# Recommendation tower on one core: one-hot lookups moved ahead of most transposes in each half pair

### What is the reference?

```python
e = jnp.stack([tbl_0[ids[:, 0]], ..., tbl_25[ids[:, 25]]], axis=1)
combined = jnp.concatenate([dense[:, None, :], e], axis=1)        # 2048 x 27 x 128
inter = jnp.einsum('bnd,bmd->bnm', combined, combined)[:, TRIU_I, TRIU_J]
h = jnp.concatenate([dense, inter, dense], axis=1)
h = jnp.maximum(h @ W_top1 + b_top1, 0.0)                         # 607 -> 512
h = jnp.maximum(h @ W_top2 + b_top2, 0.0)                         # 512 -> 256
y = h @ W_top3
```

### What was edited?

In each half pair both lookup uses come first and second, each followed by one group of transposes, with the pieces of a layer between them; transpose groups three to five follow. ScalarE's order of copies and relus is changed to match. The last pair loses its own order (`LAST_USES`).

```diff
-    USES = (("T", 0, 0), ("A", 0), ("T", 0, 1), ("T", 0, 2), ("T", 0, 3), ("A", 1), ("T", 0, 4),
-            ("T", 1, 0), ("B", 0), ("T", 1, 1), ("T", 1, 2), ("T", 1, 3), ("B", 1), ("T", 1, 4))
-    LAST_USES = USES[:11] + (("B", 1), ("T", 1, 3), ("T", 1, 4))
+    USES = (("A", 0), ("T", 0, 0), ("A", 1), ("T", 0, 1), ("T", 0, 2), ("T", 0, 3), ("T", 0, 4),
+            ("B", 0), ("T", 1, 0), ("B", 1), ("T", 1, 1), ("T", 1, 2), ("T", 1, 3), ("T", 1, 4))
...
@@ ScalarE @@
-                transposes(0, 0, i)
...
                 looked_up(("A", 0), i)
+                transposes(0, 0, i)
+                looked_up(("A", 1), i)
                 transposes(0, 1, i)
                 transposes(0, 2, i)
-                transposes(0, 3, i)
-                looked_up(("A", 1), i)
-                transposes(0, 4, i)
                 if from_pair(i, 2):
                     relu2(i - 2)
+                transposes(0, 3, i)
+                transposes(0, 4, i)
...
+                looked_up(("B", 0), i)
                 transposes(1, 0, i)
-                looked_up(("B", 0), i)
-                transposes(1, 1, i)
-                transposes(1, 2, i)
                 if from_pair(i, 1):
                     relu1(i - 1, 0)
+                looked_up(("B", 1), i)
+                transposes(1, 1, i)
+                if from_pair(i, 1):
+                    relu1(i - 1, 1)
+                transposes(1, 2, i)
+                transposes(1, 3, i)
                 if final(i):
-                    looked_up(("B", 1), i)
-                    relu1(i - 1, 1)
-                    transposes(1, 3, i)
                     split_dense(i)
                     split_pairs(i, 0)
-                    transposes(1, 4, i)
-                    for u in (1, 3):
-                        gram(i, 1, u)
+                transposes(1, 4, i)
+                if not final(i):
+                    split_dense(i)
+                for u in (1, 3):
+                    gram(i, 1, u)
...
@@ TensorE @@
             def pair(i):
+                lookups(("A", 0), i)
                 transposes(0, 0, i)
-                lookups(("A", 0), i)
-                transposes(0, 1, i)
-                transposes(0, 2, i)
                 if from_pair(i, 2):
                     layer2(i - 2, 0)
-                transposes(0, 3, i)
                 lookups(("A", 1), i)
-                transposes(0, 4, i)
+                transposes(0, 1, i)
                 if from_pair(i, 2):
                     layer2(i - 2, 1)
+                transposes(0, 2, i)
+                transposes(0, 3, i)
+                transposes(0, 4, i)
                 gram(i, 0)
                 if from_pair(i, 2):
                     layer3(i - 2)
+                lookups(("B", 0), i)
                 transposes(1, 0, i)
-                lookups(("B", 0), i)
+                if from_pair(i, 1):
+                    layer1(i - 1, 0)
+                    layer1(i - 1, 1)
+                lookups(("B", 1), i)
                 transposes(1, 1, i)
                 if from_pair(i, 1):
-                    layer1(i - 1, 0)
-                transposes(1, 2, i)
-                if from_pair(i, 1):
-                    layer1(i - 1, 1)
-                if final(i):
-                    lookups(("B", 1), i)
                     layer1(i - 1, 2)
                     layer1(i - 1, 3)
-                    transposes(1, 3, i)
-                    transposes(1, 4, i)
-                else:
-                    transposes(1, 3, i)
-                    lookups(("B", 1), i)
-                    if from_pair(i, 1):
-                        layer1(i - 1, 2)
-                    transposes(1, 4, i)
-                    if from_pair(i, 1):
-                        layer1(i - 1, 3)
+                transposes(1, 2, i)
+                transposes(1, 3, i)
+                transposes(1, 4, i)
                 gram(i, 1)
```

More of the change, by code:

```diff
@@ L90, in dlrm_tower_kernel @@
     assert PRO % 2 == 0 and STEADY % 2 == 0
-    def last_pair(i):
-        return isinstance(i, int) and i == PAIRS - 1
     def place(use, i):
@@ L97, in place @@
             return use[1], use[1]
-        p = (LAST_USES if last_pair(i) else USES).index(use)
+        p = USES.index(use)
         return p % 2, PRO + STEADY * i + p
@@ L639, in pair @@
                     act.wait_ge(s_w2, 64)
+                looked_up(("B", 0), i)
                 transposes(1, 0, i)
-                looked_up(("B", 0), i)
-                transposes(1, 1, i)
-                transposes(1, 2, i)
                 if from_pair(i, 1):
                     relu1(i - 1, 0)
+                looked_up(("B", 1), i)
[4 more added lines that the diff above has]
+                transposes(1, 3, i)
                 if final(i):
-                    looked_up(("B", 1), i)
-                    relu1(i - 1, 1)
-                    transposes(1, 3, i)
                     split_dense(i)
                     split_pairs(i, 0)
-                    transposes(1, 4, i)
-                    for u in (1, 3):
-                        gram(i, 1, u)
+                transposes(1, 4, i)
[3 more added lines that the diff above has]
+                    gram(i, 1, u)
+                if final(i):
                     act.wait_ge(s_gram_v, 2 * TILES)
```

### What does the profiler show before the change?

One profiled execution on the slowest core, in us unless ns is written; L12 is line 12 of the kernel. 1 busy time (PEld: TensorE's weight loads), 2 busy tenths in 40 slices (PEclk: granted clock), 3 DMA queues, 4 the chain that ended last, 5 costly groups with the idle time before them and its releaser, 6 DMA issues.

```text
span 403.6 us, 10594 instructions
## 1 busy us (share of the span) xinstructions
PE 347.0 (86%) x4244; PEld 328.5 (81%) x4244; DVE 200.3 (50%) x218; ACT 187.6 (46%) x292; POOL 279.7 (69%) x296
## 2 busy tenths in 40 slices
PE   1978888888969898797989799997989798899797
PEld 1977777788959898696979698897979697799696
DVE  5757696655435655461555546462455455240200
ACT  3254454445544545353545435553546455353342
POOL 6778777777777777777777777777777777774000
PEclk9999999899999999998999989998999999899899
DMA  7956253433342424242252524242242424242030
GB/s 210 267 140 189 57 111 71 98 79 86 73 101 63 101 63 89 78 89 71 59 107 63 107 63 89 78 89 72 59 106 63 103 60 92 68 91 58 7 52 1
DMA packets 70856, 35.55 MB, mean 88 GB/s; under 512 B 56549, under 2 KB 64853, under 8 KB 70834
## 3 DMA queue, kind: packets, MB, share of 16 engines
q1 hardware_dynamic: 60142, 16.15, 19.0%
q0 software_dynamic: 9216, 18.89, 18.2%
q10 hardware_dynamic: 1476, 0.19, 0.4%
HBM read 29.22 MB, written 5.98 MB: 87 GB/s over the span
## 4 chain that ended last, share of the span: by engine, by line
POOL 62%; issue 22%; PE 13%; ACT 1%; DMA 1%; POOLq 0%
POOL emb L403 62%; PE ps_t L711 3%; PE ps_g L745 2%; PE ps_m L772 1%; PE ps_m L784 1%; PE ps_t L772 1%; PE ps_m L793 1%; PE ps_t L731 1%; PE ps_g L849 1%; PE ps_t L849 1%; DMA emb<-in_tbl_dram,idx 1%; PE ps_g L784 0%; ACT featT L534 0%; DMA idx<-in_ids_dram 0%; PE ps_g L860 0%
## 5 line engine op out<-in xcount | busy, mean ns | idle before, releaser
L403 POOL DMA_INDIRECT emb<-in_tbl_dram,idx x288 | 278.8, 968 | 89.1 <-issue 87.5
L437 DVE TENSOR_TENSOR onehot<-ps_id,row 125x1024 fp32r<-125x1024 f32 (+3 forms) x136 | 153.6, 1187 | 102.9 <-PE ps_id L694 98.9
L711 PE MATMUL ps_t<-onehot,tab_h 125*128 125x256 f32 (+1 forms) x562 | 155.0, 310 | 6.6 <-DVE tab_l L448 5.5
L711 PE MATMUL ps_t<-onehot,tab_l 125*128 125x256 f32 (+1 forms) x562 | 148.8, 299 | 0.0
L711 PEld LDWEIGHTS ps_t<-onehot,tab_h 125*128 125x128 f32 x562 | 117.8, 210 | 8.0 <-issue 6.1
L711 PEld LDWEIGHTS ps_t<-onehot,tab_l 125*128 125x128 f32 x562 | 117.9, 210 | 0.0
L534 ACT COPY featT<-ps_t 128x512 f32<-128x512 f32 (+1 forms) x96 | 91.5, 1014 | 37.5 <-PE ps_t L731 36.5
L542 ACT COPY featT<-ps_t 128x256 f32<-128x256 f32 x64 | 38.4, 711 | 112.6 <-PE ps_t L711 112.6
L731 PE MATMUL ps_t<-ident,emb 128*128 128x128 f32 x304 | 49.5, 285 | 33.5 <-DMA emb<-in_tbl_dram,idx 27.1
L731 PEld LDWEIGHTS ps_t<-ident,emb 128*128 128x128 f32 x304 | 34.8, 145 | 41.0 <-issue 27.4
L745 PEld LDWEIGHTS ps_g<-featT 128*54 128x54 f32 x2048 | 55.1, 132 | 13.2 <-ACT featT L534 9.3
(11 more groups left out here) (65 smaller groups left out, 171.7 us busy)
## 6 DMA issues: line engine op xcount, KB each, us to landing
gram_dram<-gout SPq DMA_DIRECT2D x62, 91.1 KB
emb<-in_tbl_dram,idx POOLq DMA_INDIRECT x288, 2.5
z_raw<-gram_dram SPq DMA_DIRECT2D x32, 58.5 KB
gout<-in_tbl_dram SPq DMA_DIRECT2D x3, 448.0 KB
emb<-in_r_dense_features_dram SPq DMA_DIRECT2D x16, 64.0 KB, 1.9
featT<-in_tbl_dram SPq DMA_DIRECT2D x2, 448.0 KB
early<-in_tbl_dram SPq DMA_DIRECT2D x2, 448.0 KB
z_raw<-gram_dram SPq DMA_DIRECT2D x16, 52.0 KB
```

The source lines that it names most:

```text
L403: pool.indirect_dma_start(emb[:, b, k, x, :], None, tables[n - 1][:, :], bass.IndirectOffsetOnAxis(ap=idx[:, b, n - 1:n], axis=0),).then_i ...
L437: nc.vector.tensor_tensor(onehot[:, buffer(x, e), 0:c, 0:w].bitcast(fp32r), numbers, mine, ALU.is_equal).then_inc(s_onehot, 1)
L711: last = nc.tensor.matmul(out, part[:, FIRST[x] + e * c + k, :].bitcast(fp32r), onehot[:, buffer(x, e), k, 0:width(x, i)].bitcast(fp32r), ...
```

### How long did it take before?

| what | value |
|---|---|
| median of 3 runs | 404.12 us (403.68 to 404.49) |
| the profiled execution, its own time | 405.45 us |
| its span in the profile | 403.6 us |
| TensorE busy | 347.0 us (86%) |
| GpSimd busy | 279.7 us (69%) |
| VectorE busy | 200.3 us (50%) |
| ScalarE busy | 187.6 us (46%) |
| mean granted TensorE clock | 0.969 of full speed |

### What happened to the run time?

Slower: a run takes 1.6% more time than it did.

| | kernel before | changed kernel |
|---|---|---|
| median | 404.31 us (403.68 to 404.90, 4 runs) | 410.94 us (408.81 to 412.30, 4 runs) |
| ratio to before | | 1.0159, 95% interval 1.011 to 1.0209 |
| profiled execution, span | 403.6 us | 407.0 us |
| last gather starts at | 368.64 us | 372.64 us |
| from there to the end of the span | 35.0 us | 34.4 us |

The change makes the kernel about 1.6% slower, 6.6 us by the medians. The profiled execution of the changed kernel is the fastest of its four (408.81 us): its span is only 3.4 us longer than before, so it shows less than the whole loss.

What follows compares the result with a forecast made beforehand. GpSimd issuing gathers was taken as the bound up to the last pair. There, 2.2 us less 1.0, then 1.17 us more copying with TensorE 0.4 us sooner, left a 0.5 to 0.8 us gain: 403.4 us, range 402.1 to 404.9.

Steps and rivals of the forecast that it cites:

- Until the last gather the reordering only moves TensorE's waits, and that is worth nothing while GpSimd sets the pace: All pairs before the last gather: TensorE's 27.1 us of waits for gathers would only shift, with no gain.
- The last pair: Both halves of the final pair: an earlier first gram less an extra copy, a gain of about 0.5 to 0.8 us.
- running slow behind a wait: First half's gram in the final pair: TensorE runs slow after waiting, 1.0 us off the 2.2 us gain.
- one more copy in the second half: Final pair, behind layer 1: three copies instead of two, 1.17 us more, with TensorE 0.4 us sooner there.
- The way to the other side: Pair 0: late fifth group delays GpSimd's buffer, shifting its stream 1 to 2 us; 405.4 us; slower given 0.17.

### Why was the prediction wrong?

**The main cause.** The changed kernel took 410.94 us where the kernel before took 404.31. The new order lines up three groups of transposes right before the gram (the products between a tile's rows) of each half pair, and ScalarE copies a group out of PSUM more slowly (1 to 1.2 us) than TensorE transposes it (0.5 to 0.6 us). TensorE therefore waits for a PSUM bank and for the last copy, with no layer piece or lookup to cover it. Its own round of a pair went from 39.4 to 44.3 us at the same 38.5 to 38.9 us of work, measured with 5 of a tile's 18 gathers left out in both orders; the old order then took 370.24 us and the new one 412.58, one run each. With all gathers GpSimd's pace is 45.0 to 45.7 us a pair. The old order had over 5 us of slack a pair against that, the new one about 1. That slack is what TensorE needs to make up its late start behind the loading of the tables: in pair 0 the fifth group of the first tile was transposed 14 us after its gathers by the old order, 15 by the new. The old order was within 3 us of its gathers by the second tile of pair 1, the new one, in its fastest execution, only by the first tile of pair 4, and it waited for a gather first at 305 us.

**"Until the last gather the reordering only moves TensorE's waits, and that is worth nothing while GpSimd sets the pace": wrong, and the step that failed.** It was drawn from GpSimd never waiting and TensorE waiting 27.1 us for gathers, without asking how long TensorE's round would be in the new order. The waits were the slack, and the new order spent it: 27.1 us of waiting for gathers became 3.9, and waits for copies, 25.4 us in front of the gram and 13.2 us in front of transposes, took their place. The prediction did count the uncovered copies once, in the last pair, as 1.17 us; the same line of copies stands in all sixteen half pairs.

**The last pair: right in kind, the sizes only roughly.** Forecast was a gain of 0.5 to 0.8 us behind the last gather, from a gram that starts right behind the fifth group (2.2 us earlier, less 1.0 us for running slow behind a wait), less one more copy in the second half. Measured from the last gather to the end: 35.0 us before and 34.4 after. Against its tile's last gather the first half's gram started 2.7 us earlier (4.4 us behind it instead of 7.2), and it took 5.43 us instead of 3.60, so running slow cost 1.8 us and not 1.0. Counted from that gather the kernel ends only 0.2 us sooner (57.6 us instead of 57.9). With the last pair alone put back in the old order the ratio to the kernel before was 1.0066 (1.0026 to 1.0106), with the whole change on the same chip 1.0119 (1.0081 to 1.0157): the tail does not decide the time.

**The way to the other side: not what happened.** It was that the fifth group of pair 0 would come too late for GpSimd's buffer. In the changed kernel's profile GpSimd waited for TensorE once, for 0.3 us, no longer than its usual pause between two gathers.

**The late gathers: real, a part of the loss in the fastest executions, but not needed for it.** The prediction took GpSimd's stream as unchanged. In the first profile of the changed kernel the last gather started 4.0 us later than before: 2.3 us of that arose in the first 60 us, which change from run to run, and 1.7 us behind them, where VectorE's subtract of the pair products stretched one gather in most pairs by 0.5 to 0.8 us, against 0.1 to 0.7 before. At the fifth group of the last pair's first tile TensorE then waited 2.65 us for a gather, until 351.94. The bank for it had been free since about 350.1, so on-time gathers would have let it start at most some 1.8 us sooner, by an estimate from these two times, of the 3.4 us that this execution lost. With the subtract all but taken away the last gather came 4.9 us earlier, TensorE waited for no gather any more, and the kernel took 412.81 us all the same.

**The spread of the runs.** The changed kernel's four runs had spans of 407.0 us at a mean granted clock of 0.974 and of 408.5 to 410.5 at 0.961. In a 414.52 us run of the kernel without the subtract the clock fell to half right behind a stretch in which TensorE waited for copies (busy 1.01 of 4 us), and a gram took 6.02 us instead of 3.53. The changed kernel's own slower runs were not profiled: that such falls are what separates 407 from 410 us there is argued, not shown. The Trainium skill, page "TensorE: Matmul & The Clock Gate", Part 1, names two states of this clock, idle at 1.2 GHz and busy at 2.4 GHz; the stretches at 0.50 and at 1.00 agree.

**The check of the cause.** With the lookups left in front, but the layer pieces put back between the last groups of transposes, the kernel took 403.76 us (ratio to before 0.9976, 0.9949 to 1.0003). So the early lookups alone do not cost the time; the loss goes with the uncovered copies. The early lookups are not free either: TensorE waited 12.6 us for the copies of lookups there (5.0 in the kernel before), and its pair still took 43.3 to 43.7 us, not 39.4. The layer pieces took off the last 0.7 to 1.1 us, and, as far as that one profile shows, that brought the pair far enough under the 45.0 us of the gathers for TensorE to catch up by 146 us. How the 4.9 us that the pair grew by divide between the early lookups and the three groups in a row is open, and so is how the loss divides over the halves: the new order in the first half alone gave a ratio of 1.0025 (0.9998 to 1.0052), in the second alone 1.008 (1.0047 to 1.0114).

### What carries over to other kernels?

Idle time of an engine that "only waits for the slower one" is slack, and a reordering can spend it: before calling a move free, work out the engine's own round in the new order, not only what happens at the last step. Two engines that hand tiles over through two buffers need other work between the hand-overs wherever the taker is the slower one, above all right before a step that needs all of them. To see such a round, take the bound away (here some gathers) in the old and the new order and compare.

### What did the runs show of the hardware?

- A gather on GpSimd takes 0.94 us, but one that meets VectorE's subtract of two SBUF tensors is stretched, to between 1.07 and 1.73 us in the profiles before and after: in the changed kernel the subtract ran at 224.75 for 0.96 us, and the gather at 224.95 took 1.58 us. Rows from the timeline and the chain of waits:

```profile
224.75 0.96 DVE L456 TENSOR_TENSOR z_l<-z_raw,z_h 117x768 fp32r<-117x768 f32 x1 [1.48 <-ACT z_h L558]
```

```profile
224.95 1.58 POOL emb L399
```

  With the subtract cut to two columns no gather behind the first 60 us started more than 0.08 us late. So the one-hot comparisons, which read one operand from PSUM, stretched none; the two short subtracts of the dense part (0.7 us together) did so by 0.15 us at most in the changed kernel. The Trainium skill, page "GPSIMD Engine Reference", section "Specifications", says that GpSimd's SBUF interfaces are shared with VectorE, with contention when a VectorE instruction has two SBUF inputs; the trace agrees.
- GpSimd's instruction stream runs far ahead of its gathers. In the changed kernel the transposes that open tile 3 (gathers 54 to 71, counted from 0) ended at 63.7 us, and GpSimd's wait for them was over then, while that tile's first gather started at 77.80 us, 11 gathers later. With a gather of each group left out, where GpSimd did wait, a gather started 0.8 us after such transposes had ended (200.2 and 201.03 us). As far as these rows go, a buffer could be freed well over 10 us later before a gather is late for it; no run tests that.
